# A two-layer interaction network on one core: two of layer 1's full-precision blocks in three passes of rounded operands, with the rests taken by GpSimd and the products made in two halves

## What was changed

Blocks 2 and 3 of layer 1 are contracted, from the second group on, in three passes: the low part of the filter by rounded products, the high part by rounded products, and the high part by what the rounding left (`rests`). ScalarE rounds blocks 2, 3 and the part block together, in two halves of 256 columns, after steps 0 and 2. GpSimd subtracts to get the rests of group G+2, after it has folded the second duo of group G. The products are still made in two halves, the second of group G+1 after step 0 and the first of group G+2 after step 6. The filter is split once at the start. `pooled0` now lies inside `pooled0_wide`.

```diff
-PAIRS_AFTER, CONTRACT_AFTER = [0, 2], [4, 4, 5, 5, 6]
-REPEAT_AFTER = [0, 2]
-LAST_COPIES, LAST_AFTER = 3, 3
+FIRST_HALF_AFTER, SECOND_HALF_AFTER, CONTRACT_AFTER = 6, 0, [4, 4, 5, 5, 6]
+ROUND_AFTER = [0, 2]
+ROUNDED = 2
+LOW_BY_POOL = slice(2, 4)
+LAST_COPIES, LOW_AFTER = 3, 3
...
-        last_pairs = sb("last_pairs", [P, COLS], fp32r)
+        rounded = sb("rounded", [P, BLOCKS - ROUNDED, COLS], fp32r)
+        last_pairs = rounded[:, FULL - ROUNDED, :]
+        rests = sb("rests", [P, FULL - ROUNDED, COLS], fp32r)
+        filter0_high = sb("filter0_high", [P, FULL - ROUNDED, MAPS], fp32r)
+        filter0_low = sb("filter0_low", [P, FULL - ROUNDED, MAPS], fp32r)
...
+            def take_rests(G, par):
+
+                pool.wait_ge(pairs_rounded, (G + 1) * 2)
+                blocks = slice(LOW_BY_POOL.start - ROUNDED, LOW_BY_POOL.stop - ROUNDED)
+                nc.gpsimd.tensor_tensor(rests[:, blocks, :], pairs[:, par, LOW_BY_POOL, :],
+                                        rounded[:, blocks, :].bitcast(fp32), ALU.subtract).then_inc(rests_by_pool, 1)
...
+            take_rests(1, 1)
             for n in range(GROUPS * DUOS):
                 fold_duo(n // (GROUPS_OF_BT * DUOS), n // DUOS % GROUPS_OF_BT, n % DUOS)
+                if n % DUOS and n // DUOS + 2 < GROUPS:
+                    take_rests(n // DUOS + 2, n // DUOS % 2)
...
-            def take_last(G, par):
-
-                act.wait_ge(pairs_ready, pairs_made(G, FULL))
-                if positive(G):
+            def round_pairs(G, par, half):
+
+                act.wait_ge(pairs_ready, (G - 1) * 2 + BLOCKS + half + 1)
+                if half == 0:
                     act.wait_ge(block_contracted, G * BLOCKS)
-                nc.scalar.activation(last_pairs[:, :], pairs[:, par, FULL, :], ACT.Copy).then_inc(last_high_ready, 1)
+                cols = slice(half * HALF, (half + 1) * HALF)
+                nc.scalar.activation(rounded[:, :, cols], pairs[:, par, ROUNDED:BLOCKS, cols],
+                                     ACT.Copy).then_inc(pairs_rounded, 1)
...
+                    if more1 and positive(G) and step == SECOND_HALF_AFTER:
+                        copy_repeated(G + 1, 1 - par, 1)
...
-                    if more1 and step == LAST_AFTER:
-                        take_last(G + 1, 1 - par)
+                    rounds = ROUND_AFTER if positive(G) else FIRST_ROUND_AFTER
+                    for half in range(2):
+                        if more1 and step == rounds[half]:
+                            round_pairs(G + 1, 1 - par, half)
...
+                    if more2 and step == FIRST_HALF_AFTER:
+                        copy_repeated(G + 2, par, 0)
...
+                    if more1 and positive(G) and step == SECOND_HALF_AFTER:
+                        make_pairs(G + 1, 1 - par, 1)
...
+                    if more2 and step == FIRST_HALF_AFTER:
+                        make_pairs(G + 2, par, 0)
...
+                if t >= ROUNDED and positive(G):
+                    at = t - ROUNDED
+                    pe.wait_ge(pairs_rounded, (G + 1) * 2)
+                    nc.tensor.matmul(maps_sum[:, :], filter0_low[:, at, :], rounded[:, at, :], start=(t == 0), stop=False)
+                    nc.tensor.matmul(maps_sum[:, :], filter0_high[:, at, :], rounded[:, at, :], start=False, stop=False)
+                    if LOW_BY_POOL.start <= t < LOW_BY_POOL.stop:
+                        pe.wait_ge(rests_by_pool, G)
+                    nc.tensor.matmul(maps_sum[:, :], filter0_high[:, at, :], rests[:, at, :], start=False,
+                                     stop=False).then_inc(block_contracted, 1)
+                    return
```

More of the change, by code:

```diff
@@ L66 @@
 FIRST_PAIRS_AFTER = FIRST_REPEAT_AFTER = [2, 3]
+FIRST_ROUND_AFTER = [3, 3]
 DENSE_WANTED = 23
@@ L132, in dlrm_tower @@
         maps_low = sb("maps_low", [P, 2, COLS], fp32r)
-        pooled0 = sb("pooled0", [P, BATCH])
         scaled = sb("scaled", [P, 2, 2, S_FILLS * COLS])
@@ L137, in dlrm_tower @@
         pooled0_wide = sb("pooled0_wide", [P, BATCH_TILES * COLS])
+        pooled0 = pooled0_wide[:, :].rearrange("p (t c) -> p t c", t=BATCH_TILES)[:, :, 0:P]
         pooled1 = filter1_full[:, 0:BATCH]
@@ L197, in dlrm_tower @@
         pairs_ready = sem("pairs_ready")
-        last_high_ready = sem("last_high_ready")
+        pairs_rounded = sem("pairs_rounded")
+        rests_by_pool = sem("rests_by_pool")
+        filter0_rounded = sem("filter0_rounded")
+        filter0_split = sem("filter0_split")
         last_ready = sem("last_ready")
@@ L384, in fold_pooled @@
                 pool.wait_ge(pooled_folded, 2 * bt + 1)
-                nc.gpsimd.tensor_tensor(pooled0[:, bt * P:(bt + 1) * P], wide[:, 0:P], wide[:, P:2 * P],
+                nc.gpsimd.tensor_tensor(pooled0[:, bt, :], wide[:, 0:P], wide[:, P:2 * P],
                                         ALU.add).then_inc(pooled_folded, 1)
@@ L411, in _ @@
             nc.scalar.activation(last_filter[:, :], filter0_sum[:, FULL, :], ACT.Copy).then_inc(last_filter_high, 1)
+            act.wait_ge(filter0_ready, 1)
+            nc.scalar.activation(filter0_high[:, :, :], filter0_sum[:, ROUNDED:FULL, :], ACT.Copy).then_inc(filter0_rounded, 1)
             def rows_of(G):
@@ L457, in copy_repeated, with take_last_first @@
                                      ACT.Copy).then_inc(repeated_copied, 1)
-            def take_last(G, par):
-                act.wait_ge(pairs_ready, pairs_made(G, FULL))
-                if positive(G):
+            def round_pairs(G, par, half):
+                act.wait_ge(pairs_ready, (G - 1) * 2 + BLOCKS + half + 1)
+                if half == 0:
                     act.wait_ge(block_contracted, G * BLOCKS)
-                nc.scalar.activation(last_pairs[:, :], pairs[:, par, FULL, :], ACT.Copy).then_inc(last_high_ready, 1)
+                cols = slice(half * HALF, (half + 1) * HALF)
+                nc.scalar.activation(rounded[:, :, cols], pairs[:, par, ROUNDED:BLOCKS, cols],
+                                     ACT.Copy).then_inc(pairs_rounded, 1)
+            def take_last_first():
+                act.wait_ge(pairs_ready, BLOCKS)
+                nc.scalar.activation(last_pairs, pairs[:, 0, FULL, :], ACT.Copy).then_inc(pairs_rounded, 2)
             def take_y(half):
@@ L494, in group @@
                         last.then_inc(fill_scaled, 1)
[L495 to L498, removed]
+                    if not positive(G) and step in FIRST_REPEAT_AFTER:
+                        copy_repeated(1, 1, FIRST_REPEAT_AFTER.index(step))
+                    if more1 and positive(G) and step == SECOND_HALF_AFTER:
+                        copy_repeated(G + 1, 1 - par, 1)
                     if more2 and step == EARLY_AFTER:
@@ L529, in _ @@
                 act.dma_start(pairs[:, 1, t, :], rows_of_pair(1, DIST * t, 1, DIST)).then_inc(moved_loaded[1][t], 16)
-            take_last(0, 0)
+            take_last_first()
             take_maps(0, 0)
@@ L578, in _ @@
                                     last_filter[rest, :].bitcast(fp32), ALU.subtract).then_inc(last_filter_ready, 1)
+            dve.wait_ge(filter0_rounded, 1)
+            nc.vector.tensor_tensor(filter0_low[:, :, :], filter0_sum[:, ROUNDED:FULL, :],
+                                    filter0_high[:, :, :].bitcast(fp32), ALU.subtract).then_inc(filter0_split, 1)
             def take_dense():
@@ L611, in last_low @@
             def last_low(G, par):
-                dve.wait_ge(last_high_ready, G + 1)
-                nc.vector.tensor_tensor(last_pairs[LAST_LOW, :], pairs[LAST_LOW, par, FULL, :],
-                                        last_pairs[LAST_LOW, :].bitcast(fp32), ALU.subtract).then_inc(last_ready, 1)
+                dve.wait_ge(pairs_rounded, (G + 1) * 2)
+                nc.vector.tensor_tensor(rounded[LAST_LOW, FULL - ROUNDED, :], pairs[LAST_LOW, par, FULL, :],
+                                        rounded[LAST_LOW, FULL - ROUNDED, :].bitcast(fp32), ALU.subtract).then_inc(last_ready, 1)
             def split_maps(G, par):
@@ L671, in group @@
                         pool_group(G - 1)
[L672 to L676, removed]
+                    if not positive(G) and step in FIRST_PAIRS_AFTER:
+                        make_pairs(1, 1, FIRST_PAIRS_AFTER.index(step))
+                    if more1 and positive(G) and step == SECOND_HALF_AFTER:
+                        make_pairs(G + 1, 1 - par, 1)
+                    if more1 and step == LOW_AFTER:
                         last_low(G + 1, 1 - par)
@@ L736, in contract @@
                     pe.wait_ge(last_ready, G + 1)
-                    nc.tensor.matmul(maps_sum[:, :], last_filter[:, :], last_pairs[:, :], start=False,
+                    nc.tensor.matmul(maps_sum[:, :], last_filter[:, :], last_pairs, start=False,
                                      stop=True).then_inc(block_contracted, 1)
+                    return
[8 more added lines that the diff above has]
```

(4 more changed lines are left out.)

## The computation

```python
e = stack([tbl_f[ids[:, f]] for f in range(32)], axis=1)       # (1024, 32, 32)
prev = e
for W in (filter_0, filter_1):
    z = einsum('bhd,bmd->bhmd', e, prev).reshape(b, h * m, d)
    cur = relu(einsum('bpd,pn->bnd', z, W[0]))                 # (1024, 128, 32)
    prev = cur; outs.append(cur)
z = sum(concatenate(outs, axis=1), axis=-1)                    # (1024, 256)
h = concatenate([z, dense_ctx], axis=1)
h = maximum(h @ W_top1 + b_top1, 0); h = maximum(h @ W_top2 + b_top2, 0)
y = h @ W_top3
```

## The kernel as it stood

| what | before |
|---|---|
| time, median of 3 runs | 1774.78 us (1773.71 to 1775.56) |
| profiled execution, its own time | 1773.88 us |
| its span | 1772.1 us |
| TensorE matmul busy | 1727.3 us (97%) |
| VectorE busy | 1503.9 us (85%) |
| GpSimd busy | 1437.8 us (81%) |
| ScalarE busy | 1292.7 us (73%) |
| chain that ended last | PE 95%, POOL 2%, DMA 1%, issue 1% |
| granted TensorE clock | 0.999 |

### Its profile

How to read it: one execution, slowest core, us unless ns; L and a number is a source line. 1 busy time by engine, 2 the same in 40 slices (tenths; PEclk the granted TensorE clock), 3 DMA queues, 4 the chain that set the end, 5 groups by cost and what they waited for, 6 DMA issues and landing times.

```text
span 1772.1 us, 34525 instructions
## 1 busy us (share of the span) xinstructions
PE 1727.3 (97%) x6911; PEld 1287.7 (73%) x6911; DVE 1503.9 (85%) x4778; ACT 1292.7 (73%) x4579; POOL 1437.8 (81%) x791
## 2 busy tenths in 40 slices
PE   2899999999999999999999999999999999999999
PEld 1577777777777777777777777777777777777774
DVE  4688888889889889888888888888988988888883
ACT  2577777778778777777777777877777777777774
POOL 7688888888888888888888888888888886776764
PEclk9999999999999999999999999999999999999999
DMA  4211211221221221121121121122122111111100
GB/s 101 82 55 65 72 61 60 74 62 59 72 67 55 71 67 59 67 72 58 62 75 58 62 74 60 59 73 65 59 68 69 59 64 70 57 61 71 57 18 0
DMA packets 80667, 111.64 MB, mean 63 GB/s; under 512 B 11153, under 2 KB 32977, under 8 KB 80642
## 3 DMA queue, kind: packets, MB, share of 16 engines
q1 hardware_dynamic: 72186, 106.65, 17.2%
q0 software_dynamic: 8192, 4.21, 2.4%
q10 hardware_dynamic: 264, 0.52, 0.1%
HBM read 103.09 MB, written 8.26 MB: 63 GB/s over the span
## 4 chain that ended last, share of the span: by engine, by line
PE 95%; POOL 2%; DMA 1%; issue 1%; DVE 0%; ACT 0%; SPq 0%; DVEq 0%; ACTq 0%; POOLq 0%
PE inner L797 27%; PE inner L798 26%; PE inner L799 26%; PE maps_sum L742 12%; POOL embedded L355 1%; DMA pairs<-wrapped_fields 1%; PE maps_sum L737 1%; PE inner L860 1%; PE inner L779 1%; POOL scaled L369 0%; PE inner L853 0%; PE inner L848 0%; PE maps_sum L726 0%; ACT scaled L491 0%; DVE scaled L665 0%
## 5 line engine op out<-in xcount | busy, mean ns | idle before, releaser
L491 ACT ACTIVATE scaled<-inner,fields 128x128 f32<-128x128 f32 x4096 | 1114.6, 384 | 368.5 <-PE inner L799 348.8
L665 DVE SCALAR_TENSOR_TENSOR scaled<-inner,fields,scaled 128x128 f32<-128x128 f32 x4096 | 1133.8, 345 | 196.9 <-PE inner L799 156.3
L369 POOL TENSOR_TENSOR scaled<-scaled 128x2048 f32<-128x2048 f32 (+2 forms) x384 | 1088.3, 2834 | 228.5 <-DVE scaled L665 202.7
L797 PE MATMUL inner<-filter_high,maps_low 128*128 128x512 f32 x2048 | 867.4, 424 | 2.7 <-DVE maps_low L618 1.4
L798 PE MATMUL inner<-filter_low,maps_high 128*128 128x512 f32 x2048 | 810.9, 396 | 0.0
L799 PE MATMUL inner<-filter_high,maps_high 128*128 128x512 f32 x2048 | 810.9, 396 | 0.0
L797 PEld LDWEIGHTS inner<-filter_high,maps_low 128*128 128x128 f32 x2048 | 385.3, 188 | 131.3 <-issue 32.2
L798 PEld LDWEIGHTS inner<-filter_low,maps_high 128*128 128x128 f32 x2048 | 386.5, 189 | 112.8 <-issue 30.2
L799 PEld LDWEIGHTS inner<-filter_high,maps_high 128*128 128x128 f32 x2048 | 385.6, 188 | 93.1
L355 POOL DMA_INDIRECT embedded<-in_tbl,ids_all x256 | 244.3, 954 | 71.6 <-issue 49.3
L742 PE MATMUL maps_sum<-pairs,filter_sum 128*128 128x512 f32 x512 | 241.7, 595 | 4.6 <-DVE pairs L609 4.6
(11 more groups left out here) (75 smaller groups left out, 288.3 us busy)
## 6 DMA issues: line engine op xcount, KB each, us to landing
pairs<-wrapped_fields SPq DMA_DIRECT2D x250, 256.0 KB
repeated<-wrapped_fields SPq DMA_DIRECT2D x63, 256.0 KB
pairs<-wrapped_fields SPq DMA_DIRECT2D x63, 192.0 KB
wrapped_fields<-early_t SPq DMA_DIRECT2D x126, 64.0 KB
embedded<-in_tbl,ids_all POOLq DMA_INDIRECT x256
top<-in_W_top SPq DMA_DIRECT2D x2, 256.0 KB, 2.9
top<-in_W_top SPq DMA_DIRECT2D x1, 512.0 KB, 4.0
pairs<-wrapped_fields ACTq DMA_DIRECT2D x2, 256.0 KB
```

The lines of the kernel that those rows point to most:

```text
L369: nc.gpsimd.tensor_tensor(tiles[:, :, 0:width], tiles[:, :, 0:width], tiles[:, :, width:2 * width], ALU.add).then_inc(folded, 1)
L491: last = nc.scalar.activation(scaled[:, duo, a, at:at + MAPS], s_banks[a][:, c * MAPS:(c + 1) * MAPS], ACT.Copy, scale=fields[:, par, j, i ...
L665: nc.vector.scalar_tensor_tensor(out=acc, in0=v_banks[step % 2 * 2 + a][:, c * MAPS:(c + 1) * MAPS], scalar=fields[:, par, duo * 2 + a, h: ...
L797: nc.tensor.matmul(y[:, :], low, filter1_high[:, cols], start=True, stop=False)
```

## Forecast, written ahead of the run

The prediction took TensorE to bound the kernel where the change acts: 18 us won, about 9 us given back, so 1774.8 us less 9 gives 1766 us, range 1754 to 1790 us.

## Timing with the edit

The kernel now needs 16.8% more time.

The changed kernel takes 2072.39 us (median of 4, 2068.52 to 2075.18) against 1774.8 us before: a ratio of 1.1676, 95% interval 1.1656 to 1.1696. It is 298 us slower, and outside the range on record.

What follows compares the result with a forecast made beforehand.

Steps and rivals of the forecast that it cites:

- only moved, half of it from step 2 to step 6: On VectorE: the product work is only moved, half of it from step 2 to step 6; no cost given.
- its likeliest case: Whole kernel: faster by over 0.2%, chance 0.52, with 1766 us as the predicted time.
- The price of the three passes: On TensorE: two blocks fall from about 1.70 us to 1.42 us, 0.28 us off each of 63 groups, 18 us.
- about 9 us lost to it in all: ScalarE's rounding in step 0: 0.3 us of TensorE stall at full size, about half on average; about 9 us given back.
- strongest way to be slower: GpSimd's queue ends only as ScalarE wants the scaled buffer at step 0: 0.5 us a group lost, 1789 us.
- the 2.4 us that were forecast: GpSimd's subtraction of 1024 columns: 2.4 us, just fitting into 3.0 us of idle time per group ahead of its folds.

## Review

### Why the prediction was wrong

**The main cause, which it missed.** The prediction said of VectorE's products that their work "is only moved, half of it from step 2 to step 6", and put the move at nothing: it priced the engines' work and never asked when the data of a product land. In time both halves moved earlier, the first from after step 0 to after step 6 of the group before, about 6 us, and there it stands ahead of the landing of its data. The transfer that feeds it starts behind the copy of the turned fields after step 2 and ends about 21 us later; step 6 comes after 17 us. The product then holds up VectorE's scaling, TensorE behind it, and with them the next copy: 9.6 us from product to copy and 21.8 us from copy to product make 31.4 us a group instead of 26.2 us. With these moves alone, in the kernel before, the time was 2076.9 us; with the whole change it is 2072.4 us. With the whole change and the transfers in two halves, the first half's data ahead, it was 1818.1 us, without the wait. The signs stood in the trace before: the transfers were busy until 932 us, the product that read them came at 933.8 us and would have come at about 928 us in the new place. Its wait for transfers, 3.3 us in the whole run, hid a margin of only 2 us a group.

**Why a wait of 4.5 us costs 5.2 us.** While VectorE waited, TensorE lost 3.7 us, and then it ran at a granted clock of 0.58 for 3.7 us, passes 0.43 us apart instead of 0.23, which lost another 1.5 us. The prediction had no clock in it, as its likeliest case had no idle.

**The price of the three passes.** The prediction put two blocks in three passes 0.28 us under two blocks in fp32, 18 us in all. Measured, 2.17 us around two fp32 blocks fell to 1.85 us around two blocks in three passes, 0.32 us. With the products in their old places and no subtraction on GpSimd, 10 us of it arrived (1765.3 us, ratio 0.9942). In the changed kernel little or nothing of it arrived (2072.4 us against 2076.9 us with the moves alone): the contraction lies in steps 4 to 6, and the loop that set the period runs through steps 7, 0, 1 and 2 and the transfer.

**ScalarE.** The prediction estimated 0.82 us for a rounding of 768 columns and about 9 us lost to it in all. The rounding took 0.86 us. In the kernel just named, with the roundings after steps 2 and 3, some 8 us of the 18 were missing, and TensorE's weight loads waited 30 us for ScalarE between 100 and 1650 us, about 0.5 us a group, against 9.5 us in the kernel before; that these waits are the missing 8 us is a reading, no run took the roundings away. That the 8 us come near the forecast 9 says nothing of the change's own places, after steps 0 and 2, where the size of ScalarE's part stays open.

**GpSimd.** The prediction's strongest way to be slower was a GpSimd queue that ends too late for ScalarE, and 1789 us by it. The kernel was slower, but not in this way. The subtraction took the 2.4 us that were forecast (2.41 us), and the queue did not set the time: with the moves alone, GpSimd having no new work, the kernel took 2076.9 us; taking the subtraction out of the changed kernel with halved transfers gained 1.7 us (1818.1 to 1816.5 us), out of the kernel with the products in their old places and the subtraction between the gathers 6.8 us (1772.1 to 1765.3 us). What the prediction left out was that GpSimd's operation holds up VectorE's small subtraction: 1.23 us instead of 0.69 us in the changed kernel, and 6.4 us where GpSimd's subtraction and a fold follow without a gap, which with the products in their old places made a kernel of 1950.5 us.

**What the new places cost beside the transfers.** With the data landing in time the new places and smaller transfers still cost 51 us (1816.5 against 1765.3 us, both without the subtraction). By the trace TensorE waits 42 us there for VectorE, which has two products, `maps_low` and the pooling within three steps, and none without the moves. This makes VectorE's order the likely cause, but it was not tested: the shares of VectorE's order, ScalarE's roundings and the smaller pieces were not separated.

### What to carry to other kernels

Before work is moved earlier, look up when its operands land, in the trace as it stands: a consumer that hardly ever waits may sit 2 us behind its data, and then a move by more than that is a wait. Where the moved work is in order ahead of what leads to the next transfer, the wait is part of a loop and comes back in every turn: add the transfer's latency to the path from consumer to the next start, and compare with the period. And when work goes to GpSimd, look at what VectorE does at that time with both inputs in SBUF, the engines' on-chip memory.

### What the runs showed of the hardware

- VectorE's subtraction of 32 x 512, both inputs in SBUF, took 0.69 us with no fold or subtraction of GpSimd running at its start, also where a fold began 0.1 us behind it, as in the kernel before. It took 2.8 us when it started 0.1 us after a GpSimd subtraction of 2.37 us, and 6.7 us when such a subtraction was followed at once by a fold of 4.6 us. Held up like this, it ended about half a microsecond after GpSimd's operation, and did not get in between two that followed without a gap. VectorE's product of 128 x 1280, one of whose inputs is a bank that TensorE writes too, and not SBUF, kept its 1.48 us in every kernel, beside running folds too.
- The Trainium skill, "SBUF — State Buffer", section "Who interferes with whom", states that "A DVE instruction with two SBUF inputs contends with a GpSimd instruction that reads SBUF", and that one with at most one such input does not, outside the modes that use both ports. The traces agree: 6.7 us against 0.69 us for the first kind, 1.48 us unchanged for the second. In the 6.7 us the wait spans a second GpSimd operation as well.
- In the group read from the changed kernel, TensorE stood without matmuls for 3.5 us, and eight passes soon after it ran at 1.2 GHz (0.43 us apart). In the kernel with the halved transfers, with idle stretches of at most 1.1 us between 100 and 1700 us, the granted clock was 0.999.
